# Two expert stages of a two-layer gated transformer kernel: raw weights in two buffers, loops written out, rounding of the middle layer shared by ScalarE and VectorE

### Which function is being tuned?

```python
# x: (16, 100, 256), 1600 tokens in all
x = x + tanh(g_xattn[0]) * _L0_xattn_ref(ctx, ctx, _layernorm(x), ...)
x = x + tanh(g_ffn[0]) * _L0_ffn_ref(_layernorm(x), ...)     # 16 experts, top 2, 250 tokens each, silu(x w1) * (x w3) w2, FF 512
x = x + tanh(g_xattn[1]) * _L1_xattn_ref(_layernorm(x), ctx, ...)
x = x + tanh(g_ffn[1]) * _L1_ffn_ref(_layernorm(x), ...)     # 8 experts, top 2, gelu(x w1 + b1) w2 + b2, FF 1024

# one expert of layer 0
y = (jax.nn.silu(xs @ w1) * (xs @ w3)) @ w2 * vals
# one expert of layer 1
y = gelu(xs @ w1.T + b1) @ w2.T + b2
```

### What does the change do?

Raw weights get two buffers by the step's parity, each with a semaphore of its own; a load waits for the low part made two steps earlier. The loops of the expert stages are written out, so step numbers are constants. GpSimd's indirect transfers read their row numbers straight from the tables `tokens` and `blocks`, and its copies of these numbers are gone. In layer 1 the odd chunks of the middle layer are rounded by ScalarE, the even ones by VectorE.

```diff
-        raw = [ph.sb(f"{n}_raw", sh) for n, sh in zip(names, shapes)]
+        raw = [[ph.sb(f"{n}_raw{q}", sh) for n, sh in zip(names, shapes)] for q in range(2)]
...
         def steps(engine, step):
 
-            with engine.Fori(0, NX // 2 - 1) as i:
-                step(2 * i, i, 0, True)
-                step(2 * i + 1, i, 1, True)
-            step(NX - 2, NX // 2 - 1, 0, True)
-            step(NX - 1, NX // 2 - 1, 1, False)
+            for n in range(NX):
+                step(n, n // 2, n % 2, n + 1 < NX)
...
             def _(sync):
-                def load(n):
+                def load(n, q):
 
                     for j, name in enumerate(names if layer == 0 else ()):
 
-                        sync.wait_ge(w_low[j], CREDIT + n)
-                        sync.sem_inc(passed, 1)
-                        sync.dma_start(raw[j][:], ins[f"L0_ffn_{name}"][bass.ds(n, 1)].rearrange(
-                            "e (k p) f -> p (e k) f", p=P)).then_inc(w_in[j], 16)
+                        if n > 1:
+                            sync.wait_ge(w_low[j], CREDIT + n - 1)
+                        sync.dma_start(raw[q][j][:], ins[f"L0_ffn_{name}"][n].rearrange("(k p) f -> p k f", p=P)).then_inc(w_in[q][j], 16)
...
                 def rows_of(n, i, q):
 
-                    pool.wait_ge(turned[q], CREDIT + i)
-                    pool.sem_inc(pool_passed, 1)
-                    pick(n, q, 0, (2 * n, 2 * n + 1), lambda col: tokens[0:HALF, bass.ds(col, 1)], HALF)
+                    need(pool, turned[q], CREDIT + i if i else 0)
                     for h in range(2):
                         pool.indirect_dma_start(xs[q][:, h, :], None, core.rows, bass.IndirectOffsetOnAxis(
-                            ap=which[0:HALF, q, h, :], axis=0)).then_inc(x_in[q], 16)
+                            ap=tokens[0:HALF, 2 * n + h:2 * n + h + 1], axis=0)).then_inc(x_in[q], 16)
...
+                for n in range(NX):
+                    i, q = divmod(n, 2)
+                    rows_of(n, i, q)
+                    for j, name in enumerate(names):
+                        if n > 1:
+                            pool.wait_ge(w_low[j], CREDIT + n - 1)
+                        pool.indirect_dma_start(raw[q][j][:].rearrange("p k f -> p (k f)"), None, ins[f"L1_ffn_{name}"],
+                                                bass.IndirectOffsetOnAxis(ap=blocks[:, 0, n:n + 1], axis=0)).then_inc(w_in[q][j], 16)
...
                     for j in range(NW):
-                        act.wait_ge(w_in[j], 16 * (n + 1))
-                        if j == 0 and (not isinstance(n, int) or n > 1):
+                        act.wait_ge(w_in[q][j], 16 * (i + 1))
+                        if j == 0 and n > 1:
                             act.wait_ge(y_ready, CREDIT + n - 1)
-                        nc.scalar.copy(w[q][j][0][:], raw[j][:]).then_inc(w_high[j], 1)
+                        nc.scalar.copy(w[q][j][0][:], raw[q][j][:]).then_inc(w_high[j], 1)
...
                             nc.scalar.activation(whole[:, f % 2, :], ps1[f % 2][:, 0:SL], ACT.Gelu,
                                                  bias=b1[q][:, f:f + 1]).then_inc(taken, 1)
+                            if f % 2:
+                                act.wait_ge(y_ready, CREDIT + n)
+                                act.wait_ge(taken, CREDIT + n * FC + f + 1)
+                                nc.scalar.copy(hid[0][:, f, :], whole[:, f % 2, :]).then_inc(hid_by_act, 1)
...
                             dve.wait_ge(taken, CREDIT + n * FC + f + 1)
-                            v.tensor_copy(hid[0][:, f, :], whole[:, f % 2, :]).then_inc(hid_high, 1)
-                        dve.wait_ge(hid_high, CREDIT + n * FC + f + 1)
+                            if f % 2 == 0:
+                                v.tensor_copy(hid[0][:, f, :], whole[:, f % 2, :]).then_inc(hid_high, 1)
+                        if layer == 1 and f % 2:
+                            dve.wait_ge(hid_by_act, CREDIT + (n * FC + f + 1) // 2)
+                        else:
+                            dve.wait_ge(hid_high, CREDIT + (n * FC + f + 1 if layer == 0 else (n * FC + f) // 2 + 1))
                         v.tensor_tensor(hid[1][:, f, :], whole[:, f % 2, :], hid[0][:, f, :].bitcast(F32), ALU.subtract).then_inc(hidden, 1)
```

More of the change, by code:

```diff
@@ L1656, in experts_phase @@
         ps1, psX, psY = ([ph.ps(f"{n}{j}") for j in range(2)] for n in ("ps1", "psX", "psY"))
-        w_in = [ph.plain(f"w_in{j}") for j in range(NW)]
+        w_in = [[ph.plain(f"w_in{q}{j}") for j in range(NW)] for q in range(2)]
         x_in, b_in = ([ph.plain(f"{n}{q}") for q in range(2)] for n in ("x_in", "b_in"))
@@ L1660, in experts_phase @@
         y_out, done, turned = ([ph.sem(f"{n}{q}") for q in range(2)] for n in ("y_out", "done", "turned"))
-        xsT_high, xsT_low, multiplied, taken, hid_high, hidden, y_ready, y_taken = (ph.sem(n) for n in (
-            "xsT_high", "xsT_low", "multiplied", "taken", "hid_high", "hidden", "y_ready", "y_taken"))
-        passed, pool_passed, which_ready = (ph.sem(n) for n in ("passed", "pool_passed", "which_ready"))
+        xsT_high, xsT_low, multiplied, taken, hid_high, hid_by_act, hidden, y_ready, y_taken = (ph.sem(n) for n in (
+            "xsT_high", "xsT_low", "multiplied", "taken", "hid_high", "hid_by_act", "hidden", "y_ready", "y_taken"))
         if layer == 0:
@@ L1670, in experts_phase @@
             b2 = [ph.sb(f"b2_{q}", [P, D]) for q in range(2)]
-        which = ph.sb("which", [P, 2, 5, 1], I32)
-        NWHICH = 2 if layer == 0 else 5
         table = TableLoad(ph, ACT.Silu if layer == 0 else ACT.Gelu)
@@ L1687, in _ @@
             def _(sync):
-                def load(n):
+                def load(n, q):
                     for j, name in enumerate(names if layer == 0 else ()):
-                        sync.wait_ge(w_low[j], CREDIT + n)
-                        sync.sem_inc(passed, 1)
-                        sync.dma_start(raw[j][:], ins[f"L0_ffn_{name}"][bass.ds(n, 1)].rearrange(
-                            "e (k p) f -> p (e k) f", p=P)).then_inc(w_in[j], 16)
+                        if n > 1:
+                            sync.wait_ge(w_low[j], CREDIT + n - 1)
+                        sync.dma_start(raw[q][j][:], ins[f"L0_ffn_{name}"][n].rearrange("(k p) f -> p k f", p=P)).then_inc(w_in[q][j], 16)
                 def store(n, q):
                     sync.wait_ge(y_taken, CREDIT + n + 1)
-                    sync.sem_inc(passed, 1)
-                    sync.dma_start(result[bass.ds(n * SL, SL), :].rearrange("(h p) d -> p h d", p=HALF), ys[q][:]).then_inc(y_out[q], 16)
+                    sync.dma_start(result[n * SL:(n + 1) * SL, :].rearrange("(h p) d -> p h d", p=HALF), ys[q][:]).then_inc(y_out[q], 16)
                 for n in range(2):
[L1704 to L1710, removed]
+                    load(n, n)
+                for n in range(NX):
+                    if n + 2 < NX:
+                        load(n + 2, n % 2)
+                    store(n, n % 2)
                 for q in range(2):
@@ L1735, in split @@
                         pool.wait_ge(w_high[j], CREDIT + n + 1)
-                        pool.sem_inc(pool_passed, 1)
-                        pool.tensor_tensor(w[q][j][1][:], raw[j][:], w[q][j][0][:].bitcast(F32), ALU.subtract).then_inc(w_low[j], 1)
+                        pool.tensor_tensor(w[q][j][1][:], raw[q][j][:], w[q][j][0][:].bitcast(F32), ALU.subtract).then_inc(w_low[j], 1)
                 if layer == 0:
-                    for q in range(2):
-                        rows_of(q, 0, q)
@@ L1742, in _ @@
[L1742 to L1747, removed]
-                    return
[L1749 to L1760, removed]
-                        pool.wait_ge(done[q], CREDIT + i)
[L1763 to L1767, removed]
@@ new lines, in _ @@
+                    for n in range(2):
+                        rows_of(n, 0, n)
+                    for n in range(NX):
+                        if n + 2 < NX:
+                            rows_of(n + 2, n // 2 + 1, n % 2)
+                        split(n, n % 2)
+                    return
+                for n in range(NX):
+                    i, q = divmod(n, 2)
[5 more added lines that the diff above has]
+                                                bass.IndirectOffsetOnAxis(ap=blocks[:, 0, n:n + 1], axis=0)).then_inc(w_in[q][j], 16)
+                    if i:
+                        pool.wait_ge(done[q], CREDIT + i)
+                    for k, (dst, name) in enumerate(((b1[q], "b1"), (b2[q], "b2"))):
+                        pool.indirect_dma_start(dst[:], None, ins[f"L1_ffn_{name}"], bass.IndirectOffsetOnAxis(
+                            ap=blocks[:, k, n:n + 1], axis=0)).then_inc(b_in[q], 16)
@@ L1772, in turn @@
                     pe.wait_ge(x_in[q], 32 * (i + 1))
-                    if not isinstance(n, int) or n > 1:
+                    if n > 1:
                         pe.wait_ge(xsT_low, CREDIT + n - 1)
@@ L1854, in split @@
```

(2 more changed lines are left out.)

### Where does the old version spend its time?

The page is one execution under the profiler, slowest core; times in us unless marked ns, Lnnn a source line. Parts: engine busy times, 40 slices in busy tenths (PEclk is TensorE's granted clock), DMA queues, the critical chain, the costliest instruction groups (busy, mean ns, idle before and its releaser), DMA issues. The chain is left out here.

```text
span 2157.8 us, 44277 instructions
## 1 busy us (share of the span) xinstructions
PE 1683.2 (78%) x14814; PEld 1312.6 (61%) x14814; DVE 1268.1 (59%) x3144; ACT 1022.7 (47%) x2428; POOL 818.7 (38%) x804
## 2 busy tenths in 40 slices
PE   2999996289948882189999999999999546999850
PEld 1777774277738772056666666666666346888840
DVE  3577776466635664545555555555555455888865
ACT  1577774132205551155555555555555214666620
POOL 2555551200014544354333333443332006666644
PEclk9999998599959996599999999999999857999985
DMA  2100000300015652300000000000000014555622
GB/s 63 30 25 25 25 18 2 102 1 0 0 52 174 190 181 65 106 21 8 8 9 8 15 8 8 8 9 8 8 2 1 1 31 153 201 204 203 199 89 70
DMA packets 72523, 125.78 MB, mean 58 GB/s; under 512 B 16894, under 2 KB 52458, under 8 KB 67242
## 3 DMA queue, kind: packets, MB, share of 16 engines
q1 hardware_dynamic: 54890, 63.07, 9.6%
q0 software_dynamic: 17472, 60.60, 8.7%
HBM read 108.95 MB, written 14.64 MB: 57 GB/s over the span
## 5 line engine op out<-in xcount | busy, mean ns | idle before, releaser
L1142 DVE CUSTOM_DVE_ANT_0 attn_masked<-attn_psS,attn_off 100x361 f32<-100x361 f32 x256 | 135.6, 530 | 332.0 <-PE attn_psS L1010 332.0
L1093 ACT ACTIVATE attn_probs<-attn_masked,attn_least 100x361 f32<-100x361 f32 x256 | 153.1, 598 | 203.2 <-DVE attn_least L1142 200.3
L1247 POOL TENSOR_TENSOR attn_rms<-attn_rms,minus_half 128x16 f32<-128x16 f32 (+1 forms) x64 | 186.7, 2918 | 5.3
L692 ACT ACTIVATE attn_probs<-attn_masked,attn_least 100x361 f32<-100x361 f32 x256 | 151.5, 594 | 22.8 <-DVE attn_least L739 14.9
L1254 POOL COPY attn_wide_inv<-attn_inv 100x512 f32<-100x512 f32 x32 | 24.8, 773 | 285.1 <-DVE attn_inv L1153 285.1
L739 DVE CUSTOM_DVE_ANT_0 attn_masked<-attn_psS,attn_off 100x361 f32<-100x361 f32 x256 | 121.0, 525 | 15.8 <-PE attn_psS L593 15.8
L745 DVE COPY attn_probsT<-attn_psT 128x300 f32<-128x300 f32 x224 | 96.3, 465 | 54.1 <-PE attn_psT L603 54.1
L448 PE MATMUL attn_psP<-attn_wv_high,attn_ctxT_high 128*128 128x512 f32 (+3 forms) x288 | 115.5, 401 | 14.5 <-ACT attn_v L1072 5.5
L448 PE MATMUL experts_ps<-experts_xsT_high,experts_w_high 128*128 128x256 f32 x320 | 98.4, 308 | 34.5 <-ACT experts_whole L1836 24.0
L1148 DVE COPY attn_probsT<-attn_psT 128x300 f32<-128x300 f32 x256 | 119.2, 466 | 1.3 <-PE attn_psT L1016 1.3
L1868 DVE TENSOR_TENSOR experts_hid_low<-experts_whole,experts_hid_high 128x256 fp32r<-128x256 f32 (+1 forms) x224 | 96.3, 430 | 38.9 <-ACT experts_hid_high L1832 33.5
(11 more groups left out here) (344 smaller groups left out, 5499.8 us busy)
## 6 DMA issues: line engine op xcount, KB each, us to landing
experts_ew_raw<-in_L_ffn_ew_dram SPq DMA_DIRECT2D x48, 512.0 KB, 4.7
attn_ctx_raw<-in_ctx_dram SPq DMA_DIRECT2D x32, 361.0 KB, 3.0
results_dram<-experts_ys SPq DMA_DIRECT2D x20, 256.0 KB
results_dram<-experts_ys SPq DMA_DIRECT2D x16, 250.0 KB
rows_dram<-x_normed SPq DMA_DIRECT2D x2, 1600.0 KB
shared_w<-in_L_ffn_sw_dram SPq DMA_DIRECT2D x6, 512.0 KB, 6.6
x_tokens<-in_x_dram SPq DMA_DIRECT2D x1, 1600.0 KB
out_dram<-x_tokens SPq DMA_DIRECT2D x4, 400.0 KB
```

Source lines behind the costliest of these rows:

```text
L692: nc.scalar.activation(probs[:, i % 8, :], masked[:, i % 4, :], ACT.Exp, bias=least[:, q, h:h + 1], scale=-1.0, accum_out=total[:, q, h:h ...
L1093: nc.scalar.activation(probs[:, i % 4, :], masked[:, i % 2, :], ACT.Exp, bias=least[:, h:h + 1], scale=-1.0, accum_out=total[:, h:h + 1]). ...
L1142: nc.vector.tensor_tensor_reduce(masked[:, i % 2, :], psS[i % 2][0:S, 0:KEYS], off[:, b % 2, :], 1.0, 3e38, ALU.add, ALU.min, least[:, h:h ...
L1247: pool.tensor_tensor(rms[0:rows, t, :], rms[0:rows, t, :], core.half[0:rows, 0:HEADS], ALU.pow).then_inc(rms_ready, 1)
```

### What were the times without the change?

| | before |
|---|---|
| median of 3 runs | 2158.47 us (2155.03 to 2164.37) |
| profiled execution | 2159.88 us, span 2157.8 us |
| TensorE matmul busy (PE) | 1683.2 us, 78% of the span |
| VectorE busy (DVE) | 1268.1 us, 59% |
| ScalarE busy (ACT) | 1022.7 us, 47% |
| GpSimd busy (POOL) | 818.7 us, 38% |
| bytes moved by DMA | 125.78 MB |

### Did it help?

New time over old: 0.9943, so faster.

The changed kernel takes 2151.78 us (median of 17 runs, 2141.89 to 2154.44), the kernel before 2162.85 us in 17 runs beside it: a ratio of 0.9943, 95% interval 0.9933 to 0.9954, or about 12 us less by the ratio (11.1 between the two medians). The prediction was 2143 us, within 2130 to 2157.

A forecast was written before the change was run, and what follows sets the result against it. The prediction took layer 1's expert steps to be bound by a ring through VectorE and ScalarE, not the matmuls. Its sum was 2158.5 - 16 (loads) + 2 (sharing) - 1 (written-out loops) = 2143 us, range 2130 to 2157.

The forecast's parts named there:

- The ring: Layer 1's experts: a chain through VectorE and ScalarE, not the matmuls, sets the step; steps of 13.11 and 14.74 us in turn.
- The loop's turn: Layer 1's longer step: VectorE's first rounding waited 0.61 us instead of 0.25 where the loop turns; counted within the 16 us.
- The gain of the loads: Layer 1: without late weight loads every step takes about the shorter length; 1.6 us in each of ten pairs, 16 us.
- The sharing: Layer 1: ScalarE's last copy adds 0.40 us, VectorE's sooner cleared backlog saves about 0.3; net loss 0.1 per step, 2 us.
- Layer 0: Layer 0's experts: little gain, since no weight DMA is late there; 1 us gained by written-out loops.
- The table load: Layer 1: a load of 1.28 us once per pair should go, but overlaps VectorE's backlog; counted as nothing.
- the main term: Layer 1: all steps fall to about the shorter length once weight loads are no longer late, 16 us gained.

### Why was the prediction right, and where its terms were wrong?

**The cause.** The changed kernel is 0.57% faster (0.9933 to 0.9954 of the time before) because in layer 1 ScalarE no longer waits for the next weights: its waits on their DMA fall from 27.0 us in 31 places to 4.0 us in 2, and the mean step from 13.86 to 13.22 us. The second raw buffer does it. With one raw buffer put back in layer 1 the changed kernel took 0.9981 of the time before (0.9970 to 0.9991). With a second raw buffer in layer 1, written-out loops and nothing else the kernel took 0.9918 of the time before (0.9888 to 0.9947), with steady steps of 12.82 us; with the written-out loops alone 1.0012 (0.9999 to 1.0025), with steps of 13.91 us on average. The load of a weight used to wait until VectorE had made the low part of the step before; now it is issued a step ahead.

**Not the only cure.** Row numbers read straight from the tables, with written-out loops, one raw buffer and all rounding on VectorE, also took the kernel to 0.9952 (0.9927 to 0.9977). GpSimd starts a load 0.27 us after the low part that frees its buffer, where with its copies of the row numbers it took 1.17 to 3.40 us, and most loads land in time (12.9 us of waits in 12 places). The prediction gave this part of the change no term at all. The two parts cure the same wait, so their gains don't add: from 13.91 us with the loops alone the mean step of layer 1 falls by 0.99 us with the buffer, by 0.66 with the row numbers, and by 1.14, not 1.65, with both (all rounding on VectorE in each).

**The ring: right.** The prediction read the bound of layer 1 not from the engines' busy shares but from a ring, a chain of waits that closes on itself from step to step: last activation, ScalarE's rounding of the next weights, VectorE's subtractions, write of ys (the step's result), first rounding of the next step's middle layer. It held. From last activation to next first rounding a step took 8.2 to 10.75 us before and takes 8.60 us in every step now, so nearly all steps became equal, as forecast. The loop's turn, which the prediction also named, did hold VectorE's first rounding 0.61 us instead of 0.25, and with written-out loops the wait is 0.21 us; but the loops alone gained nothing.

**The gain of the loads: too small by about a quarter.** It was put at 16 us, as if the shorter of the two steps before, 13.11 us, were free of the wait. It wasn't: in that step ScalarE still waited 0.53 us for the second weight matrix. Without late loads and without the sharing the step is 12.82 us; a pair falls from 27.85 to 25.64 us, 22 us in ten pairs. Over the 19 steps of the two traces it is 20.6 us (263.3 to 242.7).

**The sharing: this step failed in size.** It was put at minus 0.1 us of gain per step, 2 us in all: ScalarE's last copy of 0.40 us on the ring, less 0.3 us because VectorE clears its backlog sooner. The copy is there, 0.41 us. The 0.3 us are not: from first rounding to last activation a step takes 4.70 us with the sharing and 4.65 without, because TensorE sets the pace there (ScalarE's idle time before the last activation ends on TensorE's matmul in both; it took 4.65 to 4.73 before the change). With all rounding back on VectorE the step fell from 13.30 to 12.82 us and the kernel to 0.9901 of the time before (0.9883 to 0.9919), against 0.9943 with the sharing: about 9 us are given back. There TensorE is busy 193.8 us of 200, so the ring holds back little of a step any more. VectorE was less busy by the sharing, but the work went to the engine whose next job the ring waits for.

**Layer 0: right in the steps, wrong at the start.** The prediction saw no late loads in its steps, and they stayed at 11.18 us. But it put 1 us of gain on the written-out loops, and the layer took 4.6 us more in the profile. Six weight loads of 512 KB are now issued at once instead of three, and the first token rows, gathered in the same microseconds, land later: from the first gather's issue to the first rounding of turned tokens it took 7.96 us before, 12.78 us after, and 9.26 us with one raw buffer put back in layer 0 alone. In all traces of this case it is 12.70 to 14.16 us with two raw buffers in layer 0 and 7.96 to 9.26 with one. In the total the kernel with one put back (0.9932, 0.9919 to 0.9946) can't be told from the changed kernel, so the price is shown by the traces only. The Trainium skill, page "DMA: Bandwidth & Descriptors", section "Issuing engines are not separate DMA queues", says that transfers started by any engine run on the same 16 DMA engines and interleave; this agrees, since these loads come from SyncE and the gathers from GpSimd.

**The table load: rightly counted as nothing.** Nine loads of 1283 ns in layer 1 became one with the written-out loops alone, and the time did not fall. In the step that the prediction read, ScalarE had made the load and the first two activations by 1915.73 us, 1.3 us before VectorE came to round the first of them at 1917.03.

**The sum.** Forecast: 16 of gain, 2 lost to sharing, 1 gained in layer 0, 15 us in all. Traces: 20.6 gained, 8.5 lost to sharing, 4.6 lost at the start of layer 0, and 1.4 gained at the start of layer 1, together about 9 of the 9.8 us between the two profiled spans; the ratio of all runs gives about 12. The measured 2151.78 us lies 9 us above the forecast of 2143, 4 of them because the kernel before, put at 2158.5, took 2162.85 beside it. The mechanism of the main term was right. That the total came so near was partly luck: the gain and the cost of sharing were both put too small, and the two errors have opposite signs.

### What carries over to other kernels?

Find the ring that sets a step, and ask of each part of a change whether it shortens that ring; moving work from a busier engine to a less busy one lengthens the step when the new place is on the ring and the old one had slack that another engine's pace would hide. A late load can be cured by freeing its buffer sooner or by issuing it faster; two cures of one wait don't add, so try each alone before both are paid for. A deeper buffer also starts more loads at once: it may pay to give a stage's first operands their transfer ahead of loads that are only wanted a step later, which no run here tried.

### What did the runs show of the hardware?

GpSimd's copies of row numbers and its issues of gathers stretch when they start beside VectorE's subtraction of two tiles in SBUF. Timeline of the kernel before, VectorE and then GpSimd:

```profile
1926.99 2.29 DVE L1855 TENSOR_TENSOR experts_w_low<-experts_w_raw,experts_w_high 128x2048 fp32r<-128x2048 f32 x1
...
1913.23 0.18 POOL L1719 COPY experts_which<-blocks 128x1 int32 x1 [1.98 <-DVE experts_w_low L1855]
...
1927.09 2.24 POOL L1719 COPY experts_which<-blocks 128x1 int32 x1 [2.05 <-DVE experts_w_low L1855]
```

The copy of one number per partition takes 0.18 us, and 2.24 us when it starts 0.1 us into a subtraction of 2.29 us; both end within 0.05 us of each other. Nine of the 98 copies from 1790 us on are like this, 1.86 to 2.33 us long and ending with the subtraction; no other takes more than 0.36 us. The Trainium skill, page "SBUF — State Buffer", section "Who interferes with whom", says that a VectorE instruction with two SBUF inputs contends with a GpSimd instruction that reads SBUF, that the port pair they share is an exclusive lock, and that issue order decides who blocks. This trace agrees: the subtraction began first, and the copy ended with it. The issue of a gather stretches too: 0.94 us alone, 2.75 us when one raw buffer in layer 1 made it start beside that subtraction, with the write of ys behind it. With two raw buffers and direct row numbers the gathers of weights fall mostly outside it (median 0.94 us), with two raw buffers and GpSimd's copies kept they don't (median 1.88 us), and steady steps take 12.82 us in both once the loads run a step ahead (all rounding on VectorE in both).
